# Attention scores as pairs of 64-row, 256-column matmuls on two PSUM banks, with one spread of the keys

### What is the reference?

```python
def attention(x, w_qkv, w_proj, b_proj, gamma, beta, mask):      # third of four layers, for 64 graphs
    b, n, d = x.shape                                            # 64, 128, 256; 8 heads of 32
    qkv = (x @ w_qkv).reshape(b, n, 3, H, hd).transpose(2, 0, 3, 1, 4)
    q, k, v = qkv[0], qkv[1], qkv[2]
    attn = einsum('bhnd,bhmd->bhnm', q, k) * hd ** -0.5          # the scores
    attn = softmax(where(mask == 0, -inf, attn), axis=-1)
    o = einsum('bhnm,bhmd->bhnd', attn, v).transpose(0, 2, 1, 3).reshape(b, n, d)
    o = o @ w_proj + b_proj
    return o + layernorm(o) * gamma + beta

x = layernorm(x + einsum('nm,bmd->bnd', adj, x) @ w0 + b0)
x = layernorm(x + graph_attention(x, w1, a, adj))
x = layernorm(x + attention(x, ..., mask=adj))
x = layernorm(x + gated_recurrence(x, adj, steps=3))
```

### What does the change do?

`kd_both` now holds blocks of two heads for all four graphs of a group instead of blocks of four heads for two graphs. One step with four DMAs spreads the keys of a group, in place of two steps with four each. A score step covers a whole graph: for each key block it issues the three products twice, for rows 0 to 63 and rows 64 to 127 of the queries and keys, with 256 columns each, into bank 0 and bank 1. `mix` reads the heads in the new order of places. The five orders are new; their cut below shows how TensorE's begins.

```diff
--- before.py
+++ after.py
 TENSOR_ORDER = """
-    m_q.1+1 g_hu.1+0 g_r.0+0 m_score.0+1 g_r.1+0 m_score.1+1 g_z.0+0 m_score.2+1 g_v.0+0 g_z.1+0 g_u5.0+0
-    c_x1t.0+2 c_x1t.1+2 g_v.1+0 m_score.3+1 g_u5.1+0 g_turn.0+0 m_turn.0+1 c_h.0+2 m_turn.1+1 c_h.1+2
...
+    m_k.0+1 m_k.1+1 g_hu.0+0 m_v.0+1 g_r.0+0 m_v.1+1 m_q.0+1 m_q.1+1 g_z.0+0 g_hu.1+0 m_score.0+1 g_r.1+0
+    g_z.1+0 g_v.0+0 m_score.1+1 c_x1t.0+2 c_x1t.1+2 g_u5.0+0 g_v.1+0 g_u5.1+0 m_turn.0+1 c_h.0+2 g_turn.0+0
+    c_h.1+2 m_turn.1+1 g_a.2+0 m_mix.0+1 c_h.2+2 g_turn.1+0 c_h.3+2 m_score.2+1 g_a.3+0 g_hu.2+0 m_turn.2+1
...
-SYNC_ORDER = "m_spread.1+2 c_load+4 m_spread.0+3 g_store+1"
+SYNC_ORDER = "c_load+3 m_spread+2 g_store+0"
@@ -134,7 +134,7 @@
         fhi, flo = pair("f", [128, KB, G, N])
         k_both = sb("k_both", [128, 2, KB, G, N], F32R)
         khi, klo = k_both[:, 0, :, :, :], k_both[:, 1, :, :, :]
-        kd_both = sb("kd_both", [128, 2, KB, HB, 2, N], F32R)
+        kd_both = sb("kd_both", [128, 2, KB, 2, G, N], F32R)
         kd_hi, kd_lo = kd_both[:, 0, :, :, :, :], kd_both[:, 1, :, :, :, :]
         vs = sb("vs", [128, G, D])
         P = [sb(f"p{i}", [128, H, N]) for i in range(2)]
@@ -339,22 +339,17 @@
                     sp.wait_ge(xb_done, g)
                     sp.dma_start(xin[:, :, :], x[bass.ds(g * G, G)].rearrange("g n d -> n g d")).then_inc(x_loaded, 16)
 
-            def spread_k(g, pair_):
-
-                if pair_ == 0:
-                    if later(g):
-                        sp.wait_ge(sc_mm, scores(g, 0))
-                    else:
-                        sp.wait_ge(k_zeros, 1)
-                    sp.wait_ge(k_lo, KB * g + KB)
+            def spread_k(g):
+                if later(g):
+                    sp.wait_ge(sc_mm, scores(g, 0))
                 else:
-                    sp.wait_ge(sc_mm, scores(g, 2 * KB))
-                own = slice(2 * pair_, 2 * pair_ + 2)
+                    sp.wait_ge(k_zeros, 1)
+                sp.wait_ge(k_lo, KB * g + KB)
                 src = k_both[:, :, :, :, :].rearrange("p s k g n -> p (s k) g n").bitcast(F32)
-                dst = kd_both[:, :, :, :, :, :].rearrange("p s k h g n -> p (s k) h g n").bitcast(F32)
+                dst = kd_both[:, :, :, :, :, :].rearrange("p s k j g n -> p (s k) j g n").bitcast(F32)
                 for h in range(HB):
                     r = slice(h * HD, h * HD + HD)
-                    sp.dma_start(dst[r, :, h, :, :], src[r, :, own, :]).then_inc(k_spread, 16)
+                    sp.dma_start(dst[r, :, h % 2, :, :], src[r, :, :, :]).then_inc(k_spread, 16)
 
             def store(g):
                 sp.wait_ge(g_done, g + 1)
@@ -375,7 +370,7 @@
             pool.memset(eps[:, :], EPS).then_inc(pool_consts, 1)
 
             def zeros():
-                pool.memset(kd_both[:, :, :, :, :, :].rearrange("p s k h g n -> p (s k h g n)").bitcast(F32), 0.0).then_inc(k_zeros, 1)
+                pool.memset(kd_both[:, :, :, :, :, :].rearrange("p s k j g n -> p (s k j g n)").bitcast(F32), 0.0).then_inc(k_zeros, 1)
                 pool.wait_ge(ld_const, 16 * N_CONST)
 
             def rstd(n, own, tiles, stats, ve, pow_, nm, done):
@@ -553,7 +548,7 @@
             def o_hi_part(g, b):
                 act.wait_ge(o_mm, G * g + b + 1)
                 if b == 0:
-                    act.wait_ge(k_spread, 16 * HB * (2 * g + 2))
+                    act.wait_ge(k_spread, 16 * HB * (g + 1))
                 act.activation(khi[:, :, b, :], MP[:, 0, 0:KB * N].rearrange("p (k n) -> p k n", k=KB),
                                ACT.Copy).then_inc(o_hi, 1)
 
@@ -1027,20 +1022,24 @@
                 pe.wait_ge(v_copied, 2 * g + o + 1)
                 features(MP, o, WQ, fhi, flo).then_inc(q_mm, 1)
 
-            def score(g, n):
-                b, k_ = divmod(n, KB)
+            def score(g, b):
                 if b == 0:
                     pe.wait_ge(q_lo, KB * g + KB)
+                    pe.wait_ge(k_spread, 16 * HB * (g + 1))
                 if b == 1:
-                    pe.wait_ge(sc_max, scores(g, n - KB) + 1)
-                if b % 2 == 0:
-                    pe.wait_ge(k_spread, 16 * HB * (2 * g + b // 2 + 1))
-                if b >= 2 and k_ == 0:
+                    pe.wait_ge(sc_max, scores(g, KB))
+                if b >= 2:
                     pe.wait_ge(o_lo, G * g + b - 1)
-                if b >= 2 and k_ == 1:
-                    pe.wait_ge(pt_copied, scores(g, n - 2 * KB) + 1)
-                three(pe, MP[:, k_, :], (fhi[:, k_, b, :], flo[:, k_, b, :]),
-                      (kd_hi[:, k_, :, b % 2, :], kd_lo[:, k_, :, b % 2, :]), True, True).then_inc(sc_mm, 1)
+                    pe.wait_ge(pt_copied, scores(g, KB * (b - 1)))
+                halves = [slice(64 * t, 64 * t + 64) for t in range(2)]
+                for k_ in range(KB):
+                    cols = slice(k_ * 2 * N, k_ * 2 * N + 2 * N)
+                    for q_, kd, first, end in ((fhi, kd_lo, True, False), (flo, kd_hi, False, False),
+                                               (fhi, kd_hi, False, True)):
+                        for t, rows in enumerate(halves):
+                            last = pe.matmul(MP[:, t, cols], q_[rows, k_, b, :], kd[rows, k_, :, b, :], start=first, stop=end)
+                            if k_ == KB - 1 and end:
+                                last.then_inc(sc_mm, 1)
 
             def turn(g, n):
                 b, k_ = divmod(n, KB)
@@ -1061,7 +1060,7 @@
                     for h_ in range(HB):
                         f = k_ * 128 + h_ * HD
                         last = pe.matmul(MP[h_ * HD:h_ * HD + HD, 0, k_ * N:k_ * N + N],
-                                         vs[:, b, f:f + HD], PT[b % 2][:, k_ * HB + h_, :], start=True, stop=True)
+                                         vs[:, b, f:f + HD], PT[b % 2][:, h_ // 2 * HB + 2 * k_ + h_ % 2, :], start=True, stop=True)
                 last.then_inc(o_mm, 1)
 
             def proj(g, i):
```

More of the change, by code:

```diff
@@ L40 @@
 TENSOR_ORDER = """
-    m_q.1+1 g_hu.1+0 g_r.0+0 m_score.0+1 g_r.1+0 m_score.1+1 g_z.0+0 m_score.2+1 g_v.0+0 g_z.1+0 g_u5.0+0
-    c_x1t.0+2 c_x1t.1+2 g_v.1+0 m_score.3+1 g_u5.1+0 g_turn.0+0 m_turn.0+1 c_h.0+2 m_turn.1+1 c_h.1+2
-    g_a.2+0 m_mix.0+1 c_h.2+2 g_turn.1+0 m_score.4+1 c_h.3+2 m_score.5+1 g_a.3+0 g_hu.2+0 c_s2+2 m_turn.2+1
-    m_turn.3+1 g_r.2+0 g_hu.3+0 g_r.3+0 m_mix.1+1 g_z.2+0 m_score.6+1 m_score.7+1 g_v.2+0 g_u5.2+0
-    m_turn.4+1 c_et+2 m_turn.5+1 g_z.3+0 c_hp.0+2 m_mix.2+1 c_hp.1+2 g_v.3+0 g_u5.3+0 m_turn.6+1 m_turn.7+1
@@ L46 @@
-    g_turn.2+0 m_mix.3+1 g_a.4+0 g_turn.3+0 m_proj.0+1 g_a.5+0 m_proj.1+1 c_y.0+3 c_y.1+3 g_hu.4+0 g_r.4+0
-    g_hu.5+0 g_r.5+0 g_z.4+0 g_z.5+0 g_v.4+0 g_v.5+0 g_u5.4+0 g_u5.5+0 c_out0.0+3 m_x3t+1 g_a.0+1 g_a.1+1
-    g_turn.4+0 m_x2t.0+2 m_x2t.1+2 c_out0.1+3 g_turn.5+0 m_k.0+2 m_k.1+2 g_hu.0+1 m_v.0+2 m_v.1+2 m_q.0+2
+    m_k.0+1 m_k.1+1 g_hu.0+0 m_v.0+1 g_r.0+0 m_v.1+1 m_q.0+1 m_q.1+1 g_z.0+0 g_hu.1+0 m_score.0+1 g_r.1+0
+    g_z.1+0 g_v.0+0 m_score.1+1 c_x1t.0+2 c_x1t.1+2 g_u5.0+0 g_v.1+0 g_u5.1+0 m_turn.0+1 c_h.0+2 g_turn.0+0
@@ new lines @@
+    c_h.1+2 m_turn.1+1 g_a.2+0 m_mix.0+1 c_h.2+2 g_turn.1+0 c_h.3+2 m_score.2+1 g_a.3+0 g_hu.2+0 m_turn.2+1
+    c_s2+2 g_hu.3+0 m_turn.3+1 g_r.2+0 g_r.3+0 m_mix.1+1 g_z.2+0 m_score.3+1 c_et+2 g_z.3+0 c_hp.0+2 g_v.2+0
+    m_turn.4+1 c_hp.1+2 g_u5.2+0 m_turn.5+1 g_v.3+0 m_mix.2+1 g_u5.3+0 c_y.0+3 m_turn.6+1 m_turn.7+1
+    g_turn.2+0 c_y.1+3 m_mix.3+1 g_a.4+0 m_proj.0+1 g_turn.3+0 m_proj.1+1 g_a.5+0 g_hu.4+0 g_hu.5+0 g_r.4+0
+    g_r.5+0 g_z.4+0 g_z.5+0 g_v.4+0 g_v.5+0 c_out0.0+3 g_u5.4+0 g_u5.5+0 m_x3t+1 c_out0.1+3 g_a.0+1
@@ L49 @@
+    m_x2t.0+2 m_x2t.1+2 g_turn.4+0 g_a.1+1 g_turn.5+0
 """
 SCALAR_ORDER = """
[L51 to L59, removed]
@@ L60 @@
-    g_hucopy.4+1 c_yhi.1+4 c_norm1.0+3 g_rtanh.4+1 g_hucopy.5+1 m_norm0.1+2 g_rtanh.5+1 g_rhi.4+1 g_rhi.5+1
-    g_vtanh.4+1 g_ztanh.4+1 c_norm1.1+3 g_ztanh.5+1
+    c_etcopy+3 g_rhi.3+1 g_ztanh.2+1 m_exp.6+2 m_ptcopy.4+2 c_eluexp.0+3 g_vtanh.2+1 m_ptcopy.5+2 m_exp.7+2
+    m_ohi.2+2 g_ztanh.3+1 g_vtanh.3+1 c_eluexp.1+3 c_yhi.0+4 m_ptcopy.6+2 m_ptcopy.7+2 g_hncopy.2+1
+    m_ohi.3+2 g_hhi.2+1 g_ahi.4+1 g_hhi.3+1 c_yhi.1+4 g_hncopy.3+1 g_ahi.5+1 c_norm1.0+3 m_norm0.0+2
+    g_hucopy.4+1 g_hucopy.5+1 g_rtanh.4+1 g_rtanh.5+1 g_rhi.4+1 m_norm0.1+2 g_rhi.5+1 c_norm1.1+3
@@ new lines @@
+    g_ztanh.4+1 g_vtanh.4+1 g_vtanh.5+1 g_ztanh.5+1 m_ht+2 m_h0hi+2 m_x2hi.0+3 m_x2hi.1+3 m_khi.0+3
+    g_ahi.0+2 g_ahi.1+2 g_hucopy.0+2 m_khi.1+3 m_vcopy.0+3 m_vcopy.1+3 g_rtanh.0+2 m_qhi.0+3 m_qhi.1+3
+    g_norm+1 g_hucopy.1+2 c_norm0.0+4 g_rhi.0+2 m_exp.0+3 g_rtanh.1+2 c_norm0.1+4 g_rhi.1+2 m_exp.1+3
+    c_x1hi.0+4 g_ztanh.0+2 c_x1hi.1+4 g_vtanh.0+2 g_ztanh.1+2 m_exp.2+3 g_vtanh.1+2 c_hcopy.0+4 g_hncopy.0+2
+    m_ptcopy.0+3 m_ptcopy.1+3 g_hhi.0+2 c_hcopy.1+4 m_ohi.0+3 g_hhi.1+2 g_hncopy.1+2 g_ahi.2+2 m_exp.3+3
@@ L62 @@
+    g_ahi.3+2 c_hcopy.2+4 c_hcopy.3+4 g_hucopy.2+2 m_exp.4+3 g_hucopy.3+2 m_ptcopy.2+3 m_ptcopy.3+3 c_exp+4
```

(26 more changed lines are left out.)

### What did one profiled run look like?

The page is one execution under the profiler, slowest core; times in us unless marked ns, Lnnn a source line. Parts: engine busy times, 40 slices in busy tenths (PEclk is TensorE's granted clock), DMA queues, the critical chain, the costliest instruction groups (busy, mean ns, idle before and its releaser), DMA issues.

```text
span 1494.6 us, 27313 instructions
## 1 busy us (share of the span) xinstructions
PE 1411.4 (94%) x8768; PEld 1194.3 (80%) x8768; DVE 1227.9 (82%) x3824; ACT 1037.6 (69%) x2716; POOL 567.2 (38%) x843
## 2 busy tenths in 40 slices
PE   4677999999999999999999999999999999999985
PEld 4556888888888888888888888888888888878864
DVE  5556898988889898888989888898988888897865
ACT  3464858677685867768596776859677685967643
POOL 2334253433425243342624434262444426242300
PEclk7889999999999999999999999999999999999998
DMA  5010101020110102011010201101020110101000
GB/s 151 15 29 15 29 12 47 1 58 1 30 29 15 43 1 57 1 29 29 15 43 1 58 1 29 29 15 43 1 57 2 29 30 15 30 1 43 1 15 14
DMA packets 41294, 39.90 MB, mean 27 GB/s; under 512 B 3776, under 2 KB 41152, under 8 KB 41152
## 3 DMA queue, kind: packets, MB, share of 16 engines
q1 hardware_dynamic: 41152, 38.16, 10.1%
HBM read 12.98 MB, written 8.39 MB: 14 GB/s over the span
## 4 chain that ended last, share of the span: by engine, by line
PE 86%; DVE 6%; ACT 4%; issue 2%; DMA 1%; POOL 1%; SPq 0%; ACTq 0%; DVEq 0%; POOLq 0%
PE GP L257 8%; PE GP L258 8%; PE GP L259 8%; PE MP L257 6%; PE MP L259 6%; PE MP L258 6%; PE GQ L257 6%; PE GQ L258 6%; PE GQ L259 6%; PE GP L956 5%; PE MP L1055 3%; PE MP L1063 2%; PE CP L257 2%; PE GQ L1127 2%; PE CP L1006 2%
## 5 line engine op out<-in xcount | busy, mean ns | idle before, releaser
L437 POOL TENSOR_TENSOR p<-p,prd 128x512 f32<-128x512 f32 x128 | 133.3, 1042 | 363.1 <-DVE prd L810 363.1
L542 ACT ACTIVATE p<-p,pnm 128x128 f32<-128x128 f32 x512 | 198.7, 396 | 9.7 <-DVE pnm L804 9.7
L257 PE MATMUL GP<-a_lo,w_hi 128*128 128x512 f32 x384 | 157.4, 410 | 0.0
L258 PE MATMUL GP<-a_hi,w_lo 128*128 128x512 f32 x384 | 151.7, 395 | 0.0
L259 PE MATMUL GP<-a_hi,w_hi 128*128 128x512 f32 x384 | 151.6, 395 | 0.0
L609 ACT ACTIVATE hv<-GP,bias_v 128x512 f32<-128x512 f32 x96 | 65.3, 680 | 86.5 <-PE GP L259 86.4
L800 DVE CUSTOM_DVE_ANT_0 p<-MP,mask 128x128 f32<-128x128 f32 x512 | 118.1, 286 | 2.1 <-issue 2.0
L386 POOL TENSOR_TENSOR cln_ve<-cln_mv,eps 128x2 f32<-128x2 f32 x64 | 26.8, 419 | 200.2 <-DVE cln_mv L711 200.2
L542 ACT ACTIVATION_READ_ACCUMULATOR p<-p,pnm 128x1 f32 x512 | 100.0, 195 | 0.0
L257 PE MATMUL CP<-w_lo,c_hi 128*128 128x256 f32 (+1 forms) x256 | 81.2, 317 | 17.6 <-DVE c_lo L730 16.2
L885 DVE TENSOR_TENSOR hv<-hv,ht 128x512 f32<-128x512 f32 x96 | 66.2, 689 | 31.1 <-ACT hv L609 31.1
(11 more groups left out here) (198 smaller groups left out, 4864.5 us busy)
## 6 DMA issues: line engine op xcount, KB each, us to landing
kd_both<-k_both SPq DMA_DIRECT2D x128, 128.0 KB, 2.6
xin<-in_x SPq DMA_DIRECT2D x16, 512.0 KB, 4.2
out<-hv SPq DMA_DIRECT2D x16, 512.0 KB, 2.9
p<-in_w SPq DMA_DIRECT2D x2, 256.0 KB, 4.6
p<-in_wqkv SPq DMA_DIRECT2D x2, 256.0 KB, 6.0
pt<-in_w SPq DMA_DIRECT2D x2, 256.0 KB, 3.3
hu<-in_w SPq DMA_DIRECT2D x2, 256.0 KB, 4.4
rt<-in_w SPq DMA_DIRECT2D x2, 256.0 KB, 5.0
```

The source lines that it names most:

```text
L257: pe.matmul(dst, lhs[0], rhs[1], start=start, stop=False)
L258: pe.matmul(dst, lhs[1], rhs[0], start=False, stop=False)
L437: pool.tensor_tensor(p, p, prd[b % 2][:, block_heads(k_)].unsqueeze(2).to_broadcast((128, HB, N)), ALU.mult).then_inc(sc_norm, 1)
L542: last = act.activation(p[:, h_, :], p[:, h_, :], ACT.Exp, bias=pnm[b % 2][:, h_:h_ + 1], scale=SCALE, accum_out=pden[b % 2][:, h_:h_ + 1])
```

### How long did it take before?

| | before |
|---|---|
| median of three runs (lowest to highest) | 1496.27 us (1494.88 to 1497.87) |
| profiled execution, its own time | 1496.48 us |
| its span in the profile | 1494.6 us |
| TensorE matmuls, busy | 1411.4 us (94%), 8768 instructions |
| TensorE weight loads, busy | 1194.3 us (80%), 8768 instructions |
| VectorE, busy | 1227.9 us (82%), 3824 instructions |
| ScalarE, busy | 1037.6 us (69%), 2716 instructions |
| GpSimd, busy | 567.2 us (38%), 843 instructions |
| chain that ended last, by engine | TensorE 86%, VectorE 6%, ScalarE 4% |
| key spread DMAs | 128 of 128 KB, 2.6 us to landing |

### Faster or slower?

Change in run time: -1.2%.

The kernel after takes 1477.91 us (median of four runs, 1477.6 to 1478.53) against 1495.58 us for the one before in the same comparison: a ratio of 0.9881 with a 95% interval of 0.9864 to 0.9898. It is 17.7 us faster, and the forecast was 36 us.

The account below looks back on a forecast made before the run. The prediction took TensorE's full queue to bound the kernel: 1496 us, less 44 us for paired score matmuls, plus 8 us for new waits, head and tail, gave 1460 us, within 1446 to 1499 us.

Parts of the forecast that it names:

- What bounds the kernel: Mid-kernel: TensorE bounds it, busy 79.56 of 80 us; time taken from its queue shortens the kernel until other engines' waits show.
- Pairs run together: Score matmuls: two 256-column halves on different rows and banks run together, 384 pairs taking 45.7 us, 43.8 us less.
- the rival that was forecast at 1499 us: Score matmuls: halves' weight loads don't overlap, 91.4 us replaces 89.5 us; slower by over 0.2% had chance 0.21.
- The cost of the pairs: Score blocks: 384 pairs x 0.119 us take 45.7 us, in place of about 89.5 us for 384 matmuls of 512 columns.
- the mix step: Evidence for array pieces running together: sixteen 32-column matmuls span 0.64 us, sixteen full ones 1.95 us; column pieces only.
- The 8 us for new waits, head and tail: Whole kernel under the new orders: 8 us taken off the gain for new waits and for head and tail.
- rise towards 90%: VectorE in the middle stretch: its busy share, 87%, was to rise towards 90%.
- The fear: Score steps: a graph's score now waits for both banks of its predecessor, VectorE rises towards 90%; 8 us covered new waits, head and tail.
- The merged key transfer: Key spread: the merged transfer has the same bytes and lies ahead of its use; no separate time was given.

### Why was the prediction right in its direction and half off in its size?

The change replaced, for each graph, six full-height score matmuls of 512 columns by twelve half-height ones of 256 columns that run in pairs on two banks. The forecast was 1460 us in a range of 1446 to 1499 us; measured were 1477.9 us against 1495.6 us.

**What bounds the kernel: right.** The prediction said that TensorE's queue is full and that time taken from it shortens the kernel. It was busy 79.93 of 80 us after the change as well, and a group of four graphs fell from 86.77 to 85.50 us; sixteen times 1.27 us is 20 us, against the 17.7 us measured.

**Pairs run together: right.** Pairs start 0.12 us apart, the distance at which single matmuls of 256 columns start. With the same twelve matmuls on all 128 rows, so that none can run beside another, the kernel took 1501.8 us; running side by side is worth 24 us, what the pairs cost at their edges already taken off. This also settles the rival that was forecast at 1499 us, in which the weight loads of the halves don't overlap and every half holds a slot of its own: that is about what the kernel takes without the overlap, and it did not happen. The Trainium skill, TensorEngine Tiling (Array Packing), Tiling Modes, says that tiles load weights and multiply in parallel; these 0.12 us agree.

**The cost of the pairs: the step that failed.** The sum counted 384 pairs at 0.119 us, 45.7 us, and nothing for going into and out of them. In a group of four graphs the half-height matmuls held TensorE's queue for 3.63 us, and all else held it 0.77 us longer than in the kernel before: (3.63 + 0.77) x 16 = 70 us. The missing 25 us are the main cause of the halved gain: in going from full to half height and back, TensorE loses 0.10 us at each of four starts, 0.39 us for each of 64 blocks, one block for each graph. Cutting each block in two, with a full-height step between the halves, doubles the passages; a pair of half blocks then cost 1.49 us where one block cost 1.10 us, and the kernel took 1526.8 us, waits for VectorE and ScalarE included. With six full-height matmuls of 256 columns in a block, which hold the queue as long as six perfect pairs but leave out half of the score columns, the edges were gone, and the kernel took 1466.0 us; about 0.45 us a group went there to a wait for VectorE that the edges had hidden. The Trainium skill, TensorEngine Tiling (Array Packing), Tiling Modes, says that a change of the tiling mode, not of the tile alone, drains TensorE; the trace agrees, as nothing of the new shape starts before the last matmul of the old one has held its usual time, and puts 0.39 us on a way in and out.

The weight loads of one block show how the 0.39 us divide. The last full-height matmul ahead of it starts at 485.67 us, its first pair at 486.00 us and the first full-height matmul behind it at 486.90 us:

```profile
485.44 0.19 PEld L259 LDWEIGHTS GQ<-h_hi,u_hi 128*128 128x128 f32 x1
486.00 0.19 PEld L1040 LDWEIGHTS MP<-kd_both,f_hi 64*128 64x128 f32 x2 [0.37 <-issue]
...
486.90 0.19 PEld L257 LDWEIGHTS GP<-a_lo,w_hi 128*128 128x128 f32 x1
```

The load for the matmul at 485.67 us starts 0.23 us ahead of it. The idle time of 0.37 us marked before the next load is put down to no other engine. At both passages the load starts only with its own matmul, 0.09 to 0.10 us after the time that the matmul before usually holds, and that first matmul then holds the queue about 0.10 us longer than usual. With the six full-height matmuls in the block's place the first load starts 0.23 us ahead again (489.32 and 489.55 us). So about half of a passage passes before the load can start, and about half is a load that is no longer hidden. This division is read from the starts; no run changed one half alone.

The cost was partly on view before the change. The prediction took the mix step, sixteen matmuls of 32 output columns that run together, as its evidence for pieces of the array and read its own span alone, not its edges. The timeline of the kernel before, just behind one such step:

```profile
507.19 0.39 PE L257 MATMUL CP<-w_lo,c_hi 128*128 128x258 f32 x1
507.42 0.28 PE L258 MATMUL CP<-w_hi,c_lo 128*128 128x258 f32 x1
507.54 0.28 PE L259 MATMUL CP<-w_hi,c_hi 128*128 128x258 f32 x1
```

The first full-height matmul behind it holds 0.23 us, the next one of the same shape 0.12 us, so 0.1 us of such a passage stood there.

**The 8 us for new waits, head and tail: wrong in kind.** The prediction added 8 us for waits under the new orders and for head and tail. TensorE waited less in the middle, not more: in the same 80 us its idle time fell from 0.44 to 0.07 us. VectorE did not rise towards 90%; it was busy 68.57 of 80 us, 86%. Without these 8 us the forecast would have been 26 us off instead of 18 us, so it was luck that they made up for a part of the edges. The fear was sound for other orders, though: with the tiles under the old orders, the blocks at the later of the old places, the kernel took 1578.4 us, since VectorE waited for the later scores and TensorE then for VectorE. And with the pairs replaced by twelve matmuls on all 128 rows, the new orders brought no queue time: all but the scores took 81.13 us a group, against 81.10 us before the change. So the gain comes from the tiles, and they need orders that leave room for them.

**The merged key transfer: right.** It was said to lie ahead of its use. A transfer of 256 KB lands in 4.5 us instead of 2.6 us for 128 KB, and TensorE waited for one only once, for 3.2 us in the head.

### What carries over to other kernels?

Row tiles give nearly their full factor inside a run of them, but each run pays a passage in and out, here 0.39 us, so count the runs, not only the matmuls: with twelve half-height matmuls in a run, over half of the gain (0.69 us) went there. Before pricing such a change, look at the starts on both sides of any tiled step that the kernel already has. And when a step of one engine is merged or moved, check whether the other in-order engines' lists fit it still; under the old lists the time came back as waits here.

### What did the runs show of the hardware that was not expected?

The passage between tile shapes costs about the same in front of short matmuls as in front of wide ones of 512 columns: in the kernel after, from a last matmul of 258 columns at 503.55 us over a score block and eight products of 128 columns to the second matmul behind them at 505.90 us are 2.35 us; less 0.12 us for the first, 0.90 us for the eight and 0.23 us for the first matmul behind them, the block costs 1.10 us again.

With the tiles under the old orders, TensorE's granted clock was 0.98 in four of the five stretches of 80 us between 400 and 800 us. In one group it fell after a wait of 1.94 us that ended at 613.90 us and one of 1.89 us that ended at 622.23 us. The windows of that place (start:end, length, busy us of TensorE, its loads, VectorE, ScalarE and GpSimd, granted clock, DMA share, GB/s):

```profile
610.00:614.00 4.00, 2.06 (x10) 1.35 (x8) 3.92 (x20) 3.20 (x12) 1.93 (x4) 1.00 0.33 113
614.00:618.00 4.00, 4.00 (x24) 3.14 (x26) 1.13 (x3) 4.00 (x13) 1.04 (x1) 1.00 0.00 0
618.00:622.00 4.00, 2.34 (x18) 1.59 (x16) 2.94 (x13) 2.99 (x12) 0.00 (x0) 1.00 0.00 0
622.00:626.00 4.00, 3.60 (x21) 3.37 (x22) 3.83 (x17) 1.60 (x4) 1.04 (x1) 0.73 0.00 0
626.00:630.00 4.00, 4.00 (x41) 3.68 (x41) 2.17 (x4) 3.09 (x9) 0.00 (x0) 0.85 0.00 0
```

TensorE was busy for 2.06 and 2.34 us of two of the three stretches ahead of the fall; means of 0.73 and 0.85 say that it ran part of each stretch at 1.2 instead of 2.4 GHz. From 623.85 us on the matmuls of 258 columns start 0.21 to 0.22 us apart instead of 0.12. By these means the slower clock takes about (0.27 + 0.15) x 4 = 1.7 us of this group, an estimate; the mean of 0.98 gives 1.6 us in 80 us. With the 4.3 us of waits that is about 6 of the 6.7 us by which a group grew outside the scores.
